# The local softmax's maximum as the bias of ScalarE's exponentials, one per head

**Trace summary.** One profiled execution on the slowest core, in us unless ns is written; L12 is line 12 of the kernel. 1 busy time (PEld: TensorE's weight loads), 2 busy tenths in 40 slices (PEclk: granted clock), 3 DMA queues, 4 the chain that ended last, 5 costly groups with the idle time before them and its releaser, 6 DMA issues. The chain is left out here.

```text
span 2228.5 us, 48681 instructions
## 1 busy us (share of the span) xinstructions
PE 1742.4 (78%) x18176; PEld 1074.8 (48%) x18176; DVE 1395.9 (63%) x2755; ACT 1152.2 (52%) x1920; POOL 673.6 (30%) x697
## 2 busy tenths in 40 slices
PE   1779889676789898768588989875678899896774
PEld 0445445344555565435355556543446555553464
DVE  2977677275866666557575767646577666663731
ACT  1445545422567776531356777652156677663233
POOL 0444332120432323312223332341143333332202
PEclk9999999777999999977799999997889999997787
DMA  5400000032521211013351112012243111101354
GB/s 202 94 14 9 9 9 2 17 92 60 137 56 42 58 44 41 16 45 94 84 120 48 45 44 57 28 28 73 64 115 97 44 50 51 55 8 42 95 164 148
DMA packets 135003, 139.29 MB, mean 63 GB/s; under 512 B 27209, under 2 KB 118473, under 8 KB 134217
## 3 DMA queue, kind: packets, MB, share of 16 engines
q1 hardware_dynamic: 130656, 127.58, 21.1%
q0 software_dynamic: 4096, 8.40, 1.3%
HBM read 104.91 MB, written 28.90 MB: 60 GB/s over the span
## 5 line engine op out<-in xcount | busy, mean ns | idle before, releaser
L986 DVE TENSOR_REDUCE mx<-PS 128x2 f32<-128x1024 f32 (+3 forms) x384 | 360.1, 951 | 111.9 <-PE PS L794 61.1
L1134 ACT ACTIVATE P<-PS 128x1024 f32<-128x1024 f32 (+3 forms) x384 | 305.9, 812 | 224.3 <-PE PS L819 113.4
L856 PE MATMUL PS<-w_qkv,hT 128*128 128x512 f32 x384 | 204.0, 630 | 5.8 <-DVE rb L1021 4.0
L1258 POOL TENSOR_TENSOR nrm<-nrm,minus_half 128x16 f32<-128x16 f32 x64 | 192.2, 3004 | 5.3
L1247 POOL COPY V_C<-V_A 64x520 f32<-64x520 f32 x56 | 39.0, 696 | 457.2 <-ACT V_A L1163 284.0
L833 PE MATMUL PS<-P,Vst 128*9 128x512 f32 (+3 forms) x1536 | 163.6, 498 | 12.3 <-ACT P L1134 11.6
L815 PE MATMUL PS<-Qs,Ks 51*128 51x512 bf16 (+3 forms) x768 | 130.8, 342 | 36.1 <-DVE mx L986 14.6
L790 PE MATMUL PS<-Ks,Qs 48*128 48x512 bf16 (+3 forms) x768 | 129.8, 334 | 28.1 <-DVE sm L1044 18.3
L1041 DVE TENSOR_REDUCE mxl<-PS 128x4 f32<-128x512 f32 x128 | 82.3, 684 | 98.4 <-PE PS L888 98.3
L1265 POOL TENSOR_TENSOR qk<-ra,nrm 128x1024 f32<-128x1024 f32 x64 | 124.0, 1937 | 56.2 <-DVE ra L1033 35.2
L459 ACT ACTIVATE h_exp<-PS,w_exp 128x128 f32<-128x128 f32 x368 | 104.2, 370 | 57.6 <-PE PS L419 57.1
(11 more groups left out here) (225 smaller groups left out, 4032.2 us busy)
## 6 DMA issues: line engine op xcount, KB each, us to landing
w_exp<-in_w_exp SPq DMA_DIRECT2D x92, 514.0 KB, 3.9
parts_dram<-parts SPq DMA_DIRECT2D x96, 128.0 KB, 2.4
xp<-xpos_dram SPq DMA_DIRECT2D x64, 128.0 KB, 2.4
Ks<-parts_dram SPq DMA_DIRECT2D x192, 32.0 KB
xg<-xg_dram SPq DMA_DIRECT2D x92, 64.0 KB, 3.1
y_dram<-y_exp SPq DMA_DIRECT2D x92, 64.0 KB, 3.6
Qs<-parts_dram SPq DMA_DIRECT2D x48, 96.0 KB
Ks<-parts_dram SPq DMA_DIRECT2D x96, 48.0 KB
```

Of the source, the lines that this page charges most:

```text
L856: pe.matmul(bank(use, n), hT[:, 128 * i:128 * i + 128], w_qkv[:, l, INNER * third:INNER * third + INNER], start=True, stop=True).then_inc( ...
L986: dve.reduce_max(mx[:, G % 2, 2 * p:2 * p + 2, i % 4, lo // 512], two_banks(("ma", "mb"), m, hi - lo), AX.X).then_inc(S("max_read"), 1)
L1134: act.activation(P[:, n % NP, :, 0:hi - lo], two_banks(("ka", "kb"), n, hi - lo), ACT.Exp, scale=1.0 / math.sqrt(DH)).then_inc(S("exp"), 1)
L1258: pool.tensor_tensor(flat, flat, minus_half[:, 0:2 * LH], ALU.pow).then_inc(S("nrm"), 1)
```

**Timings so far.**

- time, median of 3 runs: 2244.64 us (2241.16 to 2245.38)
- profiled execution: time, span: 2230.23 us, 2228.5 us
- TensorE (PE) busy: 1742.4 us, 78%
- VectorE (DVE) busy: 1395.9 us, 63%
- ScalarE (ACT) busy: 1152.2 us, 52%
- GpSimd (POOL) busy: 673.6 us, 30%
- mean granted TensorE clock: 0.906 of full speed

**Reference program.**

```python
sim = jnp.einsum('bhwid,bhwjd->bhwij', bq, bk)            # 64 queries x 128 keys, per window and head
mask = (i < j) | (i > j + WINDOW) | (j == -1)
sim = jnp.where(mask, -jnp.finfo(sim.dtype).max, sim)
attn = jax.nn.softmax(sim, axis=-1)                        # the change is in here
out = jnp.einsum('bhwij,bhwjd->bhwid', attn, bv)
```

**Patch.** VectorE no longer subtracts. It takes the maxima of both banks and negates the 128 x 8 of them; ScalarE then computes eight exponentials of 128 x 128, each from a quarter of a score bank, with the negated maximum of its head as the bias, into `sm`. The score banks are thus given back by the exponentials, and the wait for the turning of the tile before moves from VectorE to ScalarE. The planner's prices, dependencies and bank releases are altered to match, so the order on every engine is planned anew.

```diff
-                    add("DVE", "less_max", n, 2.85, [("PE", "scores", n), n and ("PE", "turn_p0", n - 1)], frees=("s0", "s1"))
-                    add("ACT", "weights", n, 1.06, [("DVE", "less_max", n)])
+                    add("DVE", "less_max", n, 1.6, [("PE", "scores", n), n and ("ACT", "weights", n - 1)])
+                    add("ACT", "weights", n, 2.4, [("DVE", "less_max", n), n and ("PE", "turn_p0", n - 1)], frees=("s0", "s1"))
...
-                         "s0": "less_max", "s1": "less_max", ...
+                         "s0": "p", "s1": "p", ...
...
                         def less_max(n):
                             dve.wait_ge(S("scores"), n + 1)
                             if n:
-                                dve.wait_ge(S("p0_turned"), n)
-                            s = [bank(f"s{g}", n).rearrange("p (k j) -> p k j", k=4) for g in range(2)]
+                                dve.wait_ge(S("p"), n)
                             for g in range(2):
-                                dve.reduce_max(mxl[:, 4 * g:4 * g + 4], s[g], AX.X).then_inc(S("local_max"), 1)
-                            for g in range(2):
-                                dve.wait_ge(S("local_max"), 2 * n + g + 1)
-                                last = dve.tensor_tensor(sm[:, 4 * g:4 * g + 4, :], s[g], mxl[:, 4 * g:4 * g + 4].unsqueeze(2).to_broadcast([128, 4, 128]), ALU.subtract)
-                            last.then_inc(S("less_max"), 1)
+                                dve.reduce_max(mxl[:, 4 * g:4 * g + 4], bank(f"s{g}", n).rearrange("p (k j) -> p k j", k=4), AX.X).then_inc(S("local_max"), 1)
+                            dve.wait_ge(S("local_max"), 2 * n + 2)
+                            dve.tensor_scalar(mxl[:], mxl[:], -1.0, None, ALU.mult).then_inc(S("less_max"), 1)
...
                         def weights(n):
                             act.wait_ge(S("less_max"), n + 1)
-                            act.activation(sm[:], sm[:], ACT.Exp).then_inc(S("p"), 1)
+                            if n:
+                                act.wait_ge(S("p0_turned"), n)
+                            for h in range(LH):
+                                last = act.activation(sm[:, h, :], bank(f"s{h // 4}", n, 128 * (h % 4), 128 * (h % 4) + 128), ACT.Exp, bias=mxl[:, h:h + 1])
+                            last.then_inc(S("p"), 1)
```

**After the run.** New time over old: 1.014, so slower.

| | before | after |
|---|---|---|
| time, median | 2245.01 us (2241.16 to 2253.52) | 2277.21 us (2271.89 to 2287.99) |
| ratio | | 1.014, 95% interval 1.010 to 1.0181: slower by 32 us |
| profiled execution: time, span | 2230.23, 2228.5 us | 2271.89, 2270.2 us |
| TensorE busy | 1742.4 us | 1771.1 us |
| VectorE busy | 1395.9 us | 1343.1 us |

The two profiled spans differ by 41.7 us, more than the medians' 32, as the profiled execution of before was faster than the four timed ones. TensorE is busy 28.7 us longer with the same matmuls, and idle 13.0 us longer (486.1 to 499.1, span less busy time).

The account below looks back on a forecast made before the run. The prediction took TensorE as nearest its limit in the long mixed stage. A cost of 20 to 50 us for longer-held score banks, less 15 to 25 from a lighter VectorE, was counted as 12 net: 2257 us, range 2230 to 2288.

Parts of the forecast that it names:

- TensorE is what the others act through: Long mixed stage: TensorE, busy 37.41 of 40 us, is nearest its limit; ScalarE and VectorE matter through making it wait.
- VectorE loses 74 us: Per tile, two subtractions go and one tiny negation comes: 1.15 us less, 64 times, 74 us of busy time.
- ScalarE gains 86 to 122 us: Per tile, eight 128x128 exponentials replace one of 1.06 us: 1.3 to 1.9 us more, 86 to 122 in all.
- The chain from scores to weights grows by 0.2 to 0.8 us: Per tile, from scores to weights: 0.2 to 0.8 us longer, much of it hidden under other work.
- TensorE waits 20 to 50 us more for score banks held longer: Score banks held 1.5 to 2.5 us longer per tile, felt in one in five to one in three: 20 to 50 us.
- The rival: VectorE's shorter queue feeds TensorE sooner, idle banks take the longer hold: 2226 us; chance of faster by over 0.2%: 0.30.
- A lighter VectorE gives back 15 to 25 us because the causal maxima come sooner: Mixed stage: VectorE, with less work, reaches its maxima of the causal scores sooner, giving back perhaps 15 to 25 us.
- The net of 12 us: Whole kernel: the cost of longer-held score banks less the lighter VectorE's return, counted as 12 us net, for 2257 us.

**Why the prediction was right on the time and wrong on the way.**

**The main cause** is the fixed order that the planner made for the new prices, not a longer step at run time. With the change's order kept and ScalarE's extra time taken out of it (four exponentials per tile instead of eight), the kernel was still 1.32% slower than before (interval 0.62 to 2.01), as the change was at 1.4%; the interval leaves room for a smaller part that is ScalarE's. With the old steps put into the change's order it was 2.6% slower.

**How the order costs time.** TensorE's waits that the causal maxima ended rose from 47.6 to 81.0 us. VectorE's order puts a layer norm's statistics ahead of such maxima; the statistics wait for a copy that took about 10 us from its issue (84.0 us of waiting before, 104.5 after), the maxima hold a bank, and TensorE stands, once in each of the three mixed phases with experts: 6.92, 6.97 and 6.85 us as against 2.65, 2.69 and 2.83 before. With half the exponentials these waits were 87.4 us in all, so ScalarE's time is not behind them. With the old order and the eight exponentials they were 35.1, so the order is. Much of the rise only takes the place of other waits; those of the matmuls for the score banks and for the weights fell from 29.1 to 11.4 us. TensorE's idle time as a whole grew by 13.0 us, about as much as those three long stalls (20.7 against 8.2).

**The clock costs more than the waits.** Of the 41.7 us between the profiled spans 13.0 are more idle time of TensorE, and 28.7 are the same matmuls at a lower clock: 0.906 of full speed granted on average before, 0.889 after. At a long stall TensorE was idle, the clock was 0.50 (1.2 GHz) when it began again, and four transpositions took 1.09 us; at the higher level four took 0.63. In the phases with experts TensorE worked 67.8 us at the lower level before and 123.7 after; half of the 55.9 more is 28.0, an estimate, and its busy time in those phases grew by 27.3. Which waits set off the added spells is not shown: at the boundary of the long stall it worked about as long at the lower level before (3.4 us) as after (3.8). In time at the lower level, idle or not, the whole launch has 2 x (1 - 0.889) x 2270.2 - 2 x (1 - 0.906) x 2228.5, about 85 us more by the granted clock, an estimate. The Trainium skill, "TensorE: Matmul & The Clock Gate", section "HAM oscillation — how this bites in real kernels", puts the cost of such time at half of it, which would be an estimate of 42 us here; the trace shows 28.7, as TensorE stood idle for a part of that time (769 to 771 us at one long stall).

Step by step:

- **TensorE is what the others act through: right.** The whole loss lies in the three mixed phases that carry experts (12.5, 18.8 and 10.8 us) and appears as TensorE's idle time and clock.
- **VectorE loses 74 us: nearly right.** 81.7 us of subtractions went, 14.4 us of negations came: 67.3 us.
- **ScalarE gains 86 to 122 us: too large.** It gained 71.7. A single 128x128 exponential took 388 ns, near the Gelu's 370 that the term was built on, but eight in a row overlap and took 2.18 us: each after the first added (2.18 - 0.388) / 7 = 0.256 us. The Trainium skill, "ScalarE: Activation LUTs", section "What `ACT_TABLE_LOAD` costs", gives about 280 ns + 0.833 ns per element for one with a bias from memory, by estimate 387 ns here, which the 388 bear out, and an overlap of some 93 ns; the trace shows 388 - 256 = 132 for scores in PSUM, and 96 with eight exponentials that read `sm` in SBUF (389 ns each, 2.44 us in all).
- **The chain from scores to weights grows by 0.2 to 0.8 us: it hardly grew.** By busy time, 1.12 - 1.05 is 0.07 us per tile.
- **TensorE waits 20 to 50 us more for score banks held longer: this step failed.** Weight loads waited 34.2 us for the last reader of those banks before and 22.6 after, and matmuls 24.7 and 11.4. The new order was planned with the later release. The prediction took the order as given, with the hold laid on top of it; the order was what changed. The rival, that the new plan would keep the longer hold out of the way, was right on this step and yet wrong on the time, 2226 us.
- **A lighter VectorE gives back 15 to 25 us because the causal maxima come sooner: this gain did not come.** VectorE's idle time ahead of those maxima rose from 111.9 to 184.6 us, and TensorE waited 33.4 us more for them. The time saved on VectorE turned into waiting for TensorE and for the copy. That is the order's doing and no proof against the lighter VectorE: within the change's order the old steps had 100.1 us of these waits and lost 2.6%, the lighter ones with half the exponentials 87.4 us and 1.3%, though their bank releases differ too. Nor does VectorE's idle time ahead of the maxima decide anything by itself: with the old steps planned at 2.95 us in place of 2.85 it was 166.3, at a loss of 0.7%.
- **The net of 12 us (the middles of its own terms give 15) came out at 32**, on the forecast side and inside the range by luck: two wrong terms, a cost that did not come where it was expected and a gain that was lost to the order, left the sum near enough.

The hold and ScalarE's time are not innocent everywhere. In the old order, eight exponentials in place of one, and nothing else, cost 1.8% (they ran 156.3 us there, 17 more than in the change), and TensorE's matmuls then waited 38.5 us for the weights as against 4.4. The new order hides that and pays at the causal maxima instead.

**What stays open.** With one price of the planner moved by 0.1 us the old work lost 0.7 and 1.6%, so the order of before was the best of the three tried. Old steps stood at 0, 0.7 and 1.6%, new steps at 1.4, 1.5 and 2.4%: means of 0.8 and 1.8%. With three orders each, spread that widely, some 1% may be due to what the new steps force on the planner and the rest to a good order lost, or the split may be another. The waits behind the causal maxima speak for a part that belongs to the new prices, as they were 47 to 49 us in all three plans for the old steps with the old releases and 73 to 100 us in every run whose plan was made for the new ones. What in the new prices brings them isn't shown: a longer planned hold with the old steps brought 82.7 us by itself, the new prices with a short hold 73.0. They don't explain all: with the price of 2.75 the old steps had 49.1 us of them and still lost 1.6%. The new steps in the old order, with the banks given back by the exponentials, weren't tried.

**What to carry to other kernels.**

Where a planner fixes the order from prices, a change to one step's price replaces the whole program: price the order as a term of its own, and run the old steps with a slightly altered price as a control before any gain or loss is put down to the steps. Time taken off an engine that waits in a fixed order can be worth nothing if the next thing in its queue waits for a transfer; look at what stands behind that wait. A stall of the engine that bounds the kernel can be paid twice, once as idle time and once at the lower clock: here 13.0 and 28.7 us of the 41.7.

**What was not expected of the hardware.**

The shifted copy of `hs` landed 10.4 to 10.5 us after its first part was issued, where the loads of `xp` and the stores of `parts`, 128 KB each, landed in a median of 2.4 us by the page before. Its first part is 127 KB and took 0.77 us of SyncE's queue; the second, of 0.8 KB, held that queue for 6.93 us in the kernel before and 7.05 in the kernel after, at the boundary shown (a median of 7.07 us in all 16 copies of either kernel). A third part of 0.2 KB, which every other copy has, held it for 0.57 us. Why so small a part takes so long was not tried.

And eight exponentials of 128x128 from PSUM, 388 ns each, pass in 2.18 us, where eight from SBUF, 389 ns each, took 2.44.
